# Loading and splitting the last five experts' weights at later tiles

### What does this kernel compute?

```
x = x + attention(layernorm(x))              # 8192 tokens of 512, 16 heads
xn = layernorm(x)
gate = softmax(xn @ Wg)                      # 8 experts
top_val, top_idx = top_k(gate, 2)
top_w = top_val / (sum(top_val) + 1e-9)
out = sum over the two chosen e of top_w[e] * (xn @ We[e])     # We[e] is 512 x 512
x = x + out
```

### Which lines change?

The loads of slots 3 to 7 are issued behind tiles 13, 15, 17, 19 and 21 in place of 0, 2, 4, 6 and 8. `LOWERED_BEHIND` names the tiles behind which slots 2 to 7 are rounded and completed: slot 2 stays at tile 8, slot 3 goes from 10 to 25, and slots 4 to 7 go from 26, 28, 30, 32 to 27, 29, 31, 33.

```diff
-LOWERED_BEHIND = (8, 10, 26, 28, 30, 32)
+LOWERED_BEHIND = (8, 25, 27, 29, 31, 33)
+EXPERTS_LOADED = (13, 15, 17, 19, 21)
...
         def between(n):
-            if n < 2 * (NE - 3) and n % 2 == 0:
-                steps["load_expert"](3 + n // 2)
+            if n in EXPERTS_LOADED:
+                steps["load_expert"](3 + EXPERTS_LOADED.index(n))
             if n == 3:
                 steps["store_x1"](LAST, 1)
```

### What does the profiler show before the change?

One profiled execution on the slowest core, in us unless ns is written; L12 is line 12 of the kernel. 1 busy time (PEld: TensorE's weight loads), 2 busy tenths in 40 slices (PEclk: granted clock), 3 DMA queues, 4 the chain that ended last, 5 costly groups with the idle time before them and its releaser, 6 DMA issues.

```text
span 1401.5 us, 31191 instructions
## 1 busy us (share of the span) xinstructions
PE 1360.1 (97%) x10480; PEld 1120.0 (80%) x10481; DVE 891.9 (64%) x2237; ACT 555.6 (40%) x967; POOL 480.8 (34%) x338
## 2 busy tenths in 40 slices
PE   6999999999999999999999999969999999999996
PEld 5888888888888888888888888757788888888885
DVE  5558676585675766767658575587687555555553
ACT  4436355364553644545536355342232111111110
POOL 3012232322322233222232232334475444444443
PEclk9999999999999999999999999989999999999998
DMA  6866766769687676676675766749898888888886
GB/s 224 226 164 175 234 180 213 212 196 271 199 239 217 187 241 202 190 227 166 220 219 172 232 192 178 223 150 294 216 284 173 171 170 162 168 165 160 167 168 79
DMA packets 208025, 277.62 MB, mean 198 GB/s; under 512 B 16416, under 2 KB 115104, under 8 KB 205088
## 3 DMA queue, kind: packets, MB, share of 16 engines
q1 hardware_dynamic: 178096, 206.52, 51.7%
q0 software_dynamic: 29808, 69.49, 22.8%
HBM read 133.01 MB, written 142.93 MB: 197 GB/s over the span
## 4 chain that ended last, share of the span: by engine, by line
PE 90%; DMA 2%; DVE 2%; issue 2%; SPq 1%; ACT 1%; POOL 1%; POOLq 0%; DVEq 0%
PE p_pr L1268 37%; PE p_sc L1661 16%; PE p_gp L1320 11%; PE p_pr L1661 8%; PE p_sc L1284 5%; PE p_pv L1304 4%; PE p_pv L1640 3%; PE p_gp L1250 3%; DMA s_ex_x<-xs_scratch 2%; PE p_pr L1640 1%; PE p_pv L1342 1%; PE p_sc L1360 1%; PE p_gp L1342 1%; POOL xs_scratch L739 1%; SPq L1495 0%
## 5 line engine op out<-in xcount | busy, mean ns | idle before, releaser
L1268 PE MATMUL p_pr<-s_xT,s_w_split 128*128 128x512 f32 x2304 | 544.1, 393 | 0.3 <-ACT s_outs L567 0.3
L1268 PEld LDWEIGHTS p_pr<-s_xT,s_w_split 128*128 128x128 f32 x2304 | 428.9, 188 | 94.3 <-issue 6.1
L1541 POOL DMA_INDIRECT out<-s_ex_y,s_row_of x135 | 215.4, 1596 | 216.7 <-issue 115.1
L1661 PE MATMUL p_sc<-s_w_hi,s_ex_xT 128*128 x720 | 246.9, 404 | 0.4 <-DVE s_w_lo L1087 0.3
L721 POOL TENSOR_TENSOR s_wts<-s_wts,s_total 128x1024 f32<-128x1024 f32 x32 | 75.6, 2364 | 438.5 <-DVE s_total L821 438.5
L739 POOL DMA_INDIRECT xs_scratch<-s_xn,s_slot x128 | 128.7, 1006 | 194.3 <-DVE s_slot L955 156.5
L1320 PE MATMUL p_gp<-s_wo,s_a_split 128*128 128x512 f32 x744 | 173.8, 389 | 2.5 <-DVE s_a_split L844 2.5
L1320 PEld LDWEIGHTS p_gp<-s_wo,s_a_split 128*128 128x128 f32 x744 | 139.6, 188 | 31.9 <-DVE s_a_split L844 2.9
L1661 PEld LDWEIGHTS p_sc<-s_w_hi,s_ex_xT 128*128 128x128 f32 x720 | 135.7, 189 | 27.8 <-issue 1.2
L1560 ACT CAST s_ex_xT<-p_pv 128x512 fp32r<-128x512 f32 x90 | 52.8, 587 | 227.0 <-PE p_pv L1640 227.0
L1661 PE MATMUL p_sc<-s_w_lo,s_ex_xT 128*128 x360 | 140.9, 391 | 0.0
(11 more groups left out here) (184 smaller groups left out, 1740.9 us busy)
## 6 DMA issues: line engine op xcount, KB each, us to landing
s_ex_x<-xs_scratch SPq DMA_DIRECT2D x135, 260.0 KB, 3.3
s_xin<-x SPq DMA_DIRECT2D x16, 1024.0 KB, 6.2
q_scratch<-s_outs SPq DMA_DIRECT2D x64, 256.0 KB, 6.2
s_q<-q_scratch SPq DMA_DIRECT2D x64, 256.0 KB, 4.7
k_scratch<-s_outs SPq DMA_DIRECT2D x64, 256.0 KB, 5.1
s_kdi<-k_scratch SPq DMA_DIRECT2D x64, 256.0 KB
v_scratch<-s_outs SPq DMA_DIRECT2D x64, 256.0 KB, 3.5
s_v<-v_scratch SPq DMA_DIRECT2D x64, 256.0 KB, 4.6
```

Of the source, the lines that this page charges most:

```text
L1268: mm = pe.matmul(pr[:, o % 2, :], w_split[:, sp_, w, c, f:f + P], xT[:, mp, c, :], start=(n == 0), stop=(n == 3 * C - 1))
L1541: pool.indirect_dma_start(out, bass.IndirectOffsetOnAxis(row_of[:, r:r + 1].bitcast(U32), 0), yout[:, r % Y_RING, :], None, compute_op=ALU ...
L1661: mm = pe.matmul(fo[r % PR_RING], xT[:, r % PR_RING, s_, c, :], w.rearrange("p e m -> p (e m)"), start=(k == 0), stop=(k == 3 * C - 1))
```

### How long did it take before?

| | |
|---|---|
| time, median of 3 runs | 1403.61 us (1402.75 to 1405.29) |
| profiled execution, its own time | 1403.33 us |
| its span | 1401.5 us |
| mean granted TensorE clock | 0.992 |
| PE busy | 1360.1 us (97%) |
| DVE busy | 891.9 us (64%) |
| ACT busy | 555.6 us (40%) |
| POOL busy | 480.8 us (34%) |
| HBM over the span | 197 GB/s |

### Did it help?

New time over old: 1.0018, so close to no change.

| | before | changed |
|---|---|---|
| time, median | 1404.07 us (1402.62 to 1405.99, 20 runs) | 1406.59 us (1403.74 to 1411.10, 20 runs) |
| ratio | 1 | 1.0018, 95% interval 1.0011 to 1.0025 |
| span of the profiled execution | 1401.5 us | 1405.0 us (its time 1406.82 us) |
| mean granted TensorE clock of it | 0.992 | 0.991 |

The changed kernel is slower, by 2.5 us of medians, and its times spread twice as wide. TensorE has the same instructions and is busy for 1362.0 us against 1360.1 us, so most of the 3.5 us between the two spans is waiting. The table by stretches of the changed kernel has the same columns as the earlier trace rows: busy us of PE, PEld, DVE, ACT and POOL, granted clock, DMA share, GB/s.

The account below looks back on a forecast made before the run. The prediction took TensorE to bound the kernel in expert tiles 0 to 33. It summed 1403.6 - 1.3 (early waits saved) + about 1 (new waits for tokens) = 1403.3 us, range 1401.4 to 1406.0.

Parts of the forecast that it names:

- TensorE bounds the kernel, only its waits count: Expert tiles 0 to 33, about 950 to 1060 us: TensorE busy 10.00 of 10 us, about 3.2 us a tile.
- Taking the loads away from the first tiles saves about 1.3 us: Five 1 MB loads leave 954 to 990 us, where DMA is at its limit; 1.1 to 1.5 us saved.
- a landing of 17.2 us: The worst token landing in the trace before, said to have cost TensorE waits of half a microsecond.
- The late loads demand about 340 GB/s where DMA gives 300, and a backlog runs on to 1045 us: 5 MB start at about 993 to 1021 us; backlog of 1 to 2.5 MB (4 to 8 us) until 1045 us.
- Token tiles then land in 13 to 16 us: With 8 us of DMA backlog, token landings were estimated at 13 to 16 us, against 5.2 us as a rule.
- A landing of 13 to 16 us costs 0 to 2 us: New TensorE waits from late tokens in the stretch up to 1045 us, 0 to 2 us, entered as about 1 us.
- loaded six tiles ahead, about 19 us: Claimed lead of token loads in the expert tiles: six tiles, about 19 us.
- The strongest way to the other side: Token tiles over 20 us late several times running, TensorE waits 4 to 6 us, clock falls, 1408 us; chance 0.18 (slower by over 0.2%).

### Why was the prediction wrong?

The main cause: the five loads of 1 MB, behind tiles 13 to 21, run into the dispatch of the last block's rows and the stores of the padding tiles, DMA stays at about 300 GB/s from 1000 to 1060 us, token tiles land about 16 us after their issue in place of 5 us, and TensorE waits for them. Whether the dispatch or the padding stores weigh more was not separated. In three traces of the changed kernel tiles 16 to 40 took 81.3, 80.6 and 82.6 us, in two of the kernel before 77.2 us both times: 3.4 to 5.4 us lost, 4.3 us on average. These three executions took 1406.8 to 1409.2 us, all above the median of the changed kernel, so the average is rather high. With the same loads four tiles earlier the stretch took 77.2 us and the kernel 1403.74 us; four tiles later it took 86.2 us and the kernel 1412.09 us, against 1404.08 us before. With the splits alone moved it took 77.2 us and the kernel 1404.41 us.

Point by point:

- TensorE bounds the kernel, only its waits count: right. Behind tile 40 nothing differs: from there to the end the kernel before and the changed one both took 311.3 us, and the loss ahead of it stands in TensorE's waits and the slower tiles right behind them.
- Taking the loads away from the first tiles saves about 1.3 us: right on average, and shakier than it was put. Tiles 2 to 16 took 49.4, 47.0 and 48.1 us in the three traces with early loads (48.2 us on average) and 47.0 us in all five with later ones, so 1.2 us are saved, anything from 0 to 2.4 in one execution. The prediction took it from a single trace, which had the largest: there the waits of 0.47, 0.29 and 0.35 us and the slower tiles around them came to 2.4 us. It also laid half a microsecond at the door of a landing of 17.2 us; that one cost 0.35 us, and the 0.47 us belong to a landing of 15.4 us.
- The late loads demand about 340 GB/s where DMA gives 300, and a backlog runs on to 1045 us: right in kind. The rows show 291 to 311 GB/s from 1000 to 1050 us and 289 from 1050 to 1060 us. What was left out is that the rate is divided: the backlog stood in SyncE's queue, which from 1035 to 1050 us moved 2.12 MB of 4.68 MB (141 GB/s), less than the 2.32 MB that it moved there before.
- Token tiles then land in 13 to 16 us: too short for those that cost time. Landings on record run from 9.2 to 17.5 us, and the loads of the first three tiles that TensorE waited for, tiles 28, 29 and 30, went out 16.5, 17.9 and 19.1 us before their transposes.
- A landing of 13 to 16 us costs 0 to 2 us: this term of the sum was mis-sized, it measured 3.4 to 5.4 us. Two steps in it failed. First, "loaded six tiles ahead, about 19 us" took the depth of the ring (six tile buffers that are filled in turn) for the head start. SyncE issues a load only once VectorE has prepared the tile six before it, and VectorE came late to tile 22, held up by its list work behind tile 18 (1021.18 to 1024.3 us). So the load of tile 28 went out at 1026.53 us, and TensorE wanted it at 1041.2 us (3.2 us after the transposes of 1038.00 us), which leaves 14.7 us. It was transposed at 1043.07 us. The kernel before had the same 15 us there (issued at 1026.89 us, transposed without a wait at 1041.88 us), so this could have been read in its trace. In the two other traces of the changed kernel the tile had 12.8 and 14.5 us; there VectorE had waited 1.13 and 0.85 us for late writes to the output as well. Second, the cost was judged by two late landings in the trace before that cost less than half a microsecond each. The load that took 17.2 us was wanted 16.9 us after its issue, so it was late by 0.35 us only; the load of tile 28 was late by 1.1 to 3.7 us in the three traces. In two of them tiles 28, 29 and 30 were late in a row, at about 4 us a tile in place of 3.2; in the third one wait of 3.5 us was all, with TensorE at half clock for 3.4 us behind it.
- The strongest way to the other side (loads, dispatch and pads collide, TensorE waits 4 to 6 us, its clock falls, 1408 us) was what happened. It was held for the tail: slower got 0.18 by more than 0.2%, and the measured 0.18% (0.11 to 0.25) lies just inside the 0.2%, so what was held likeliest, within 0.2%, came true, and the sign did not. By that text tokens had to land over 20 us late; about 14 to 19 us from issue to landing were enough.

The sum with the measured terms is 4.3 - 1.2 = 3.1 us, against 2.5 us between the medians (1.5 to 3.5 us by the interval); the forecast had -1.3 + 1 = -0.3 us. The times of the changed kernel spread from 1403.6 to 1411.1 us, and 10 of 32 are below 1405 us, near the 1404.07 us of the kernel before. That would fit a loss that hangs on how much head start a load has when the backlog comes, but it is not shown; 1.7 us of the spread can be clock. In one trace of 1409.2 us, and in the one with the loads four tiles later, the granted clock read 0.83 over 10 us during or right behind a wait of 3.5 or 3.9 us, so about 3.4 us at 1.2 GHz in place of 2.4. In the two traces whose longest wait there was 1.7 and 1.0 us it stayed full. What an execution of 1403.6 us looks like, with nothing lost, was not traced, and stays open; so does what raising the ring's depth would do, which wasn't tried.

### What carries over to other kernels?

A prefetch ring's head start is its depth in tiles less the lag of whoever frees its slots; read it in the trace as the time from a load's issue to the moment its consumer would want it, at the worst place. Before bulk traffic is moved, add up the demand stretch by stretch in its new place, together with everything else that is due there: here four tiles decided between 0, 4 and 9 us. A saturated DMA delays more than the load itself: here late writes held up the engine that frees the buffers, and in the kernel with the loads latest a store held SyncE for 3.4 us ahead of a token load, so that the head start shrank while the landings grew.

### What was not expected of the hardware?

The DMA backlog did not fall on all queues alike. From 1035 to 1050 us SyncE's token loads went from 5.4 to 15.9 us to land and its padding stores from 5.8 to 16.1 us, while GpSimd's indirect DMAs into the output went from 7.3 to 8.5 us only. A 1 MB load issued by SyncE at 1022.53 us took 16.8 us as well. SyncE's queue moved 2.12 MB in these 15 us with the backlog and 2.32 MB without it, GpSimd's 2.55 and 2.19 MB. So small urgent loads wait behind the bulk of their own queue, and the other queue loses little, 1 to 3 us a transfer in these traces. The Trainium skill, "DMA: Bandwidth & Descriptors", section "Queues, rings and completion order", says that each DMA engine takes turns between the queue rows that have work, a packet at a time, and consumes the descriptors of one ring in order. By that rule, the trace agrees; no run here moved the weights to another queue.

The granted clock ahead of the expert tiles differs between executions of one and the same kernel: from 920 to 930 us it was 0.70 in one trace of the kernel before and 0.50 in the other, and tile 2 came 5.0 us later in the second, more than the change itself moves. A difference of this size can't be read off one pair of spans; the stretch between two tiles can, to a few hundredths of a microsecond where nothing waits (77.21, 77.22, 77.22, 77.21 us).
